# The last normalisation of a graph transformer layer: root on ScalarE and reciprocal on VectorE in place of GpSimd's power, one more output on ScalarE and GpSimd

## The chip, the cores and the metric

The kernel runs on the 8 cores of one Trainium2 chip. Each core computes 8 of the 64 graphs, with no traffic between cores. The metric is the device time of the slowest core, in microseconds (us): 415.55 us before the change, the median of 3 runs (415.03 to 416.06).

## The reference, cut to what matters

x has 64 graphs of 128 nodes and 512 features. The layer is h = relu(layernorm(x)); a masked attention from h to edges; a masked attention back to nodes; and a feed-forward block. All in float32. The end of it, and the only part that the change touches:

```python
h = jax.nn.gelu(_lin(node_features, ffn_w1, ffn_b1), approximate=False)
out = _ln(node_features + _lin(h, ffn_w2, ffn_b2), norm3_g, norm3_b)
# _ln: (x - m) / jnp.sqrt(v + LN_EPS) * g + b, mean and variance over the 512 features
x = x + out
```

## The kernel before, in words

A core handles its 8 graphs in 2 groups of 4 (`GROUPS`, `GB`); graph b of group g is written (g, b). A graph is one tile of 128 nodes by 512 features. Each float32 matmul with weights is done as three, with operands split in a high and a low part. Both groups pass through the two attentions, then both through the feed-forward block, 16 hidden slices (`FT`) of 128 features per group: TensorE makes a slice (`half`), ScalarE applies Gelu, VectorE splits it (`split`, L932 and L934), and TensorE adds its product with w2 into four PSUM banks, one per graph (`down`, L1016).

The order of the work is one list of steps, written out by hand in `attention_steps` and `ffn_steps`. Every engine walks the same list and takes the steps that are its own, so a step's place in the list sets its place in the engine's queue. Engines wait for each other by semaphores. SyncE issues all loads and stores in its own queue.

The down products of the last four slices (`LATE_DOWNS`) are kept back and done graph by graph (`late_down`, 12 matmuls a graph), so that the last normalisation of one graph runs while TensorE does the next. For graph (1, b):

- `add_res` (L939, VectorE): PSUM sum plus the prepared residual, into `n_row`.
- `stats` (L945) and `moments` (L952, VectorE): mean and variance in `mv_out`.
- `moments` on GpSimd: variance plus epsilon (L672), then to the power -0.5 (L674), in `rstd_out`.
- `centre` (L960, VectorE): (row - mean) times gain.
- `out`: row times `rstd_out` plus `x_res` (x and the shift, prepared long before). For the graphs in `SHARED_OUTS`, graphs 0 and 1 of group 1, ScalarE scales (L806) and GpSimd adds (L680); for all others VectorE does both in one product (L968). SyncE then stores the tile (L581).

In the list, `out` of graph b - 1 stands behind the moments of graph b and ahead of its centre; the last `out` is last of all. Group 0 is normalised in the same way, between the feed-forward slices of group 1, and with all four outputs on VectorE.

ScalarE's functions come from tables that are loaded automatically, ahead of the first function that the loaded one lacks.

Of the kernel before, what the change touches and what calls it, by code (L numbers as in the profile page):

```python
# [26 lines left out]
ACT = mybir.ActivationFunctionType  # L27
# [3 lines left out]
P = 128  # L31
# [6 lines left out]
GB = 4  # L38
# [24 lines left out]
SHARED_OUTS = tuple((GROUPS - 1, b) for b in range(GB - 2))  # L63
# [200 lines left out]
def ffn_steps():  # L264
# [41 lines left out]
    for b in range(GB):  # L306
        out.extend([("late_down", b), ("add_res", 1, b), ("stats", 1, b), ("moments", 1, b)])
        if b:
            out.append(("out", 1, b - 1))
        out.append(("centre", 1, b))  # L310
    out.append(("out", 1, GB - 1))
# [25 lines left out]
def build(nc, x, adj_by_layer, w, cols, bias_rows, n2, w1, w2, ffn_cols, ffn_rows, out):  # L337
# [10 lines left out]
    with ctx:  # L348
# [7 lines left out]
        ident, neg_half = sb("ident", [P, P]), sb("neg_half", [P, 1])  # L356
        w_hi = {k: sb(f"w_{k}_hi", [P, KT, D], F32R) for k in W_ORDER}
# [83 lines left out]
        s_bias_ev = sem("s_bias_ev")  # L441
# [144 lines left out]
        def _(pool):  # L586
            nc.gpsimd.memset(ident[:, :], 0.0).then_inc(s_ident0, 1)
            nc.gpsimd.memset(neg_half[:, :], -0.5).then_inc(s_ident0, 1)
            pool.wait_ge(s_ident0, 2)
# [37 lines left out]
            for step in steps:  # L627
# [35 lines left out]
                elif step[0] == "moments":  # L663
# [4 lines left out]
                    if (g, b - 2) in SHARED_OUTS:  # L668
                        pool.wait_ge(s_scaled, b - 1)
                    else:  # L670
                        wait_alone(pool, s_out, n - 1)
# [11 lines left out]
        def _(act):  # L683
# [66 lines left out]
            for step in steps:  # L750
# [50 lines left out]

                elif step[0] == "out" and step[1:] in SHARED_OUTS:
                    g, b = step[1:]
                    act.wait_ge(s_centred, g * GB + b + 1)
                    act.wait_ge(s_rstd_out, g * GB + b + 1)
                    nc.scalar.activation(n_row[g][b], n_row[g][b], ACT.Copy,  # L806
                                         scale=rstd_out[:, b % 2:b % 2 + 1]).then_inc(s_scaled, 1)

        @block.vector
        def _(dve):  # L810
# [65 lines left out]
            for step in steps:  # L876
# [76 lines left out]
                elif step[0] == "centre":  # L953
# [4 lines left out]
                    if n == 0:  # L958
                        dve.wait_ge(s_rows, 16 * 5)
                    nc.vector.scalar_tensor_tensor(n_row[g][b], n_row[g][b], mv_out[:, b % 2, 0:1], gain3,  # L960
                                                   ALU.subtract, ALU.mult).then_inc(s_centred, 1)
                elif step[0] == "out" and step[1:] not in SHARED_OUTS:
                    g, b = step[1:]
                    n = g * GB + b
                    dve.wait_ge(s_centred, n + 1)
                    dve.wait_ge(s_rstd_out, n + 1)
                    dve.wait_ge(s_xb, n + 1)
                    nc.vector.scalar_tensor_tensor(n_row[g][b], n_row[g][b], rstd_out[:, b % 2:b % 2 + 1], x_res[b],  # L968
                                                   ALU.mult, ALU.add).then_inc(s_out, 1)
# [198 lines left out]
```

## Time and profile before

| what | value |
|---|---|
| median of 3 runs | 415.55 us |
| the profiled execution | 414.85 us |
| its slowest core, core 6: span | 412.7 us |
| the spans of all cores | 408.7 to 412.7 us |
| TensorE busy | 394.9 us, 96% |
| VectorE, ScalarE, GpSimd busy | 242.8, 171.9, 124.7 us |
| last matmul ends | 405.5 us |
| last VectorE product (L968) | 409.24 to 409.99 us |

The profile is of one execution, on the slowest core. Busy time says how much an engine did, and what sets the time is read from the chain of waits, followed back from the last instruction: here TensorE nearly to the end, and behind it the normalisation of the last graph. In the rows below a time is from the span's start. In the timeline, the bracket behind an instruction tells how long the engine stood idle before it and what ended that. DVE is VectorE, ACT is ScalarE, POOL is GpSimd, PE is TensorE, SPq is SyncE's queue.

### The profile page before, as it was taken

To read this page: it belongs to the slowest core of one execution; us is meant where nothing else is said; L and a number is where in the kernel's file an instruction comes from. 1 tells how busy PE (TensorE), PEld (TensorE's weight loads), DVE (VectorE), ACT (ScalarE), POOL (GpSimd) and SP (SyncE) were. 2 spreads that over 40 slices of the span, in tenths; PEclk is the share of its full clock that TensorE was granted. 3 is DMA by queue.
4 is the path that set the end of the run, shared out by engine and by line. 5 is a ranking of instruction groups with operands and counts; after the bars stand their busy time and mean duration, and the time that the engine had idled before them with its cause. 6 is when DMAs were issued, how large, how long until landed. Compare 5 with 4: busy or idle time off the path is not lost.

```text
span 412.7 us, 5810 instructions; the slowest of 8 cores (408.7 to 412.7 us)
## 1 busy us (share of the span) xinstructions
PE 394.9 (96%) x2104; PEld 328.8 (80%) x2104; DVE 242.8 (59%) x417; ACT 171.9 (42%) x306; POOL 124.7 (30%) x169
## 2 busy tenths in 40 slices
PE   6799997999999999999999999999999999999993
PEld 5687886888888888887888888788888888888872
DVE  4622776652546669976457875763872856512165
ACT  3543557644245556865735666522421011111110
POOL 4510496222032225221001232003950119800015
PEclk9699998999999999999999999999999999999998
DMA  7996000030002324261112423325100013000002
GB/s 198 230 258 231 2 26 29 25 103 0 0 2 65 115 78 128 78 172 60 51 51 59 128 72 78 106 73 161 68 2 0 28 51 127 2 0 0 2 0 102
DMA packets 18315, 30.54 MB, mean 74 GB/s; under 512 B 2032, under 2 KB 4080, under 8 KB 18288
## 3 DMA queue, kind: packets, MB, share of 16 engines
q1 hardware_dynamic: 18288, 30.18, 24.8%
q8 instruction: 17, 0.28, 0.3%
q14 instruction: 10, 0.08, 0.1%
HBM read 27.03 MB, written 3.15 MB: 73 GB/s over the span
## 4 chain that ended last, share of the span: by engine, by line
PE 77%; DMA 7%; DVE 5%; POOL 4%; ACT 3%; issue 2%; SPq 1%; POOLq 0%; DVEq 0%
PE bank L1007 43%; PE bank L1016 20%; PE bank L1068 5%; DMA proj_q<-in_w_q 4%; PE bank L1046 4%; PE bank L1055 3%; DMA proj_ek<-in_w_q 3%; PE bank L976 2%; DVE prob L892 1%; ACT row L772 1%; DVE peak L890 1%; DMA x_row<-in_ffn_w 1%; DVE prob L887 1%; POOL ln_row L604 1%; POOL w_ev_lo L615 1%
## 5 line engine op out<-in xcount | busy, mean ns | idle before, releaser
L646 POOL TENSOR_TENSOR row<-row,h_row 128x256 f32<-128x256 f32 x32 | 23.9, 746 | 97.5 <-DVE row L906 97.4
L799 ACT ACTIVATE proj_k<-bank,bias_up 128x512 f32<-128x512 f32 x24 | 16.5, 688 | 82.0 <-PE bank L1007 82.0
L1007 PE MATMUL bank<-hT_hi,w_q_hi 128*128 128x512 f32 x96 | 39.4, 411 | 0.0
L932 DVE CAST act_hi<-proj_k 128x512 fp32r<-128x512 f32 x24 | 16.7, 695 | 37.8 <-PE bank L1016 37.4
L1007 PE MATMUL bank<-hT_hi,w_q_lo 128*128 128x512 f32 x96 | 37.7, 392 | 0.0
L1007 PE MATMUL bank<-hT_lo,w_q_hi 128*128 128x512 f32 x96 | 37.4, 390 | 0.0
L764 ACT ACTIVATE prob<-prob 128x512 f32<-128x512 f32 x32 | 20.1, 628 | 33.4 <-DVE prob L892 33.4
L753 ACT ACTIVATE probT<-bank 128x512 f32<-128x512 f32 x32 | 19.0, 595 | 21.8 <-PE bank L1055 21.8
L887 DVE TENSOR_TENSOR prob<-bank,mask 128x512 f32<-128x512 f32 x32 | 21.9, 685 | 10.3 <-PE bank L1046 10.3
L672 POOL TENSOR_SCALAR var_out<-mv_out 128x1 f32<-128x1 f32 x8 | 5.1, 634 | 73.6 <-DVE mv_out L952 73.6
L892 DVE TENSOR_TENSOR prob<-prob,peak 128x512 f32<-128x512 f32 x32 | 23.6, 736 | 1.1
L1055 PE MATMUL bank<-ident,prob 128*128 128x128 f32 x128 | 20.2, 280 | 2.9 <-ACT prob L764 2.7
L934 DVE TENSOR_TENSOR act_lo<-proj_k,act_hi 128x512 fp32r<-128x512 f32 x24 | 22.4, 934 | 0.8
L890 DVE TENSOR_REDUCE peak<-prob 128x4 f32<-128x512 f32 x32 | 22.0, 686 | 1.1
L900 DVE RECIPROCAL recip<-bank 128x4 f32<-128x4 f32 x32 | 5.5, 173 | 27.0 <-PE bank L1068 24.2
L1007 PEld LDWEIGHTS bank<-hT_hi,w_q_lo 128*128 128x128 f32 x96 | 18.0, 188 | 4.1
L1007 PEld LDWEIGHTS bank<-hT_lo,w_q_hi 128*128 128x128 f32 x96 | 18.1, 189 | 3.2
L1007 PEld LDWEIGHTS bank<-hT_hi,w_q_hi 128*128 128x128 f32 x96 | 18.1, 188 | 3.2
L1007 PE MATMUL bank<-hT_hi,w_k_hi 128*128 128x512 f32 x48 | 19.5, 407 | 0.5 <-ACT proj_k L729 0.5
L1055 PEld LDWEIGHTS bank<-ident,prob 128*128 128x128 f32 x128 | 14.3, 144 | 5.8 <-ACT prob L764 3.7
L1007 PE MATMUL bank<-hT_hi,w_k_lo 128*128 128x512 f32 x48 | 18.8, 391 | 0.0
L1007 PE MATMUL bank<-hT_lo,w_k_hi 128*128 128x512 f32 x48 | 18.7, 390 | 0.0
(192 smaller groups left out, 1071.1 us busy)
## 6 DMA issues: line engine op xcount, KB each, us to landing
x_row<-in_ffn_w SPq DMA_DIRECT2D x32, 256.0 KB, 2.6
h_row<-in_x SPq DMA_DIRECT2D x18, 256.0 KB, 2.7
val_v<-in_x SPq DMA_DIRECT2D x8, 256.0 KB, 3.3
x_row<-in_x SPq DMA_DIRECT2D x6, 256.0 KB, 3.8
proj_q<-in_w_v SPq DMA_DIRECT2D x4, 256.0 KB, 6.4
proj_ek<-in_w_q SPq DMA_DIRECT2D x1, 1024.0 KB, 11.1
val_ev<-in_w_k SPq DMA_DIRECT2D x1, 1024.0 KB, 15.3
proj_q<-in_w_q SPq DMA_DIRECT2D x1, 1024.0 KB, 17.2
```

The lines of the kernel that those rows point to most:

```text
L646: nc.gpsimd.tensor_tensor(dst, dst, parity_heads(h_row[b % 2][:, :], par), ALU.add).then_inc(s_add, 1)
L753: nc.scalar.activation(probT[:, :], ps_probT[:, :], ACT.Copy).then_inc(s_pt_evac, 1)
L764: nc.scalar.activation(prob[unit % 2][:, :], prob[unit % 2][:, :], ACT.Exp, scale=SCALE).then_inc(s_exp, 1)
L887: nc.vector.tensor_tensor(dst, src, mask[layer][:, v // 2, :].unsqueeze(1).broadcast_to([P, HU, P]), ALU.add).then_inc(s_masked, 1)
L890: nc.vector.tensor_reduce(peak[:, unit % 2, :], dst, AX.X, ALU.max).then_inc(s_peak, 1)
L892: nc.vector.tensor_tensor(dst, dst, peak[:, unit % 2, :].unsqueeze(2).broadcast_to([P, HU, P]), ALU.subtract).then_inc(s_shift, 1)
L932: nc.vector.tensor_copy(hi, act_f(f)).then_inc(s_act_hi, 1)
L934: nc.vector.tensor_tensor(lo, act_f(f), hi.bitcast(F32), ALU.subtract).then_inc(s_act, 1)
L1007: last = nc.tensor.matmul(ps_tile[n % 2][:, :], lhsT, rhs, start=(k == 0 and i == 0), stop=(k == KT - 1 and i == 2))
L1016: mm = nc.tensor.matmul(ps_down[b][:, :], a[:, b * P:(b + 1) * P], c[t], start=(start and i == 0), stop=(stop and i == 2))
L1055: last = nc.tensor.transpose(ps_probT[:, j * P:(j + 1) * P], prob[unit % 2][:, j * P:(j + 1) * P], ident[:, :])
L1068: last = nc.tensor.matmul(ps_av[par][:, j * HV:(j + 1) * HV], probT[:, j * P:(j + 1) * P], (val_ev if layer else val_v)[:, b, 2 * j + par, ...
```

## The change

For group 1 the two GpSimd instructions behind the moments go. ScalarE takes the square root of variance plus epsilon (`Sqrt` with a bias column `eps`) into `std_out`; VectorE takes the reciprocal into `rstd_out` in a new step `invert`, behind `centre`. Graph (1, 2) joins `SHARED_OUTS`: its output is scaled on ScalarE and added on GpSimd, and only graph (1, 3) keeps VectorE's product. In the list, every graph now has its whole sequence in one piece, its `out` directly behind `invert`. Group 0 keeps GpSimd's power. `eps` is filled at the start by one more memset on GpSimd, ahead of the identity matrix. ScalarE waits for the moments, and, so that no buffer of two is overwritten, for the reciprocal two graphs back; `invert` waits for the scaling two graphs back.

```diff
--- before.py
+++ after.py
@@ -60,7 +60,7 @@
 EARLY_UPS = 8
 LATE_DOWNS = 4
 LATE = GROUPS * FT - LATE_DOWNS
-SHARED_OUTS = tuple((GROUPS - 1, b) for b in range(GB - 2))
+SHARED_OUTS = tuple((GROUPS - 1, b) for b in range(GB - 1))
 WARM_UPS = 12
 PREPS = 2 * FT
 
@@ -304,11 +304,8 @@
         if g == 1 and t == GB + 4:
             out.extend([("shift_x", 1, b) for b in range(GB)])
     for b in range(GB):
-        out.extend([("late_down", b), ("add_res", 1, b), ("stats", 1, b), ("moments", 1, b)])
-        if b:
-            out.append(("out", 1, b - 1))
-        out.append(("centre", 1, b))
-    out.append(("out", 1, GB - 1))
+        out.extend([("late_down", b), ("add_res", 1, b), ("stats", 1, b), ("moments", 1, b), ("centre", 1, b),
+                    ("invert", 1, b), ("out", 1, b)])
     return out
 
 
@@ -354,6 +351,7 @@
 
 
         ident, neg_half = sb("ident", [P, P]), sb("neg_half", [P, 1])
+        eps, std_out = sb("eps", [P, 1]), sb("std_out", [P, 2])
         w_hi = {k: sb(f"w_{k}_hi", [P, KT, D], F32R) for k in W_ORDER}
         w_lo = {k: sb(f"w_{k}_lo", [P, KT, D], F32R) for k in W_ORDER}
         hT = [sb(f"hT_{part}", [P, KT, R], F32R) for part in ("hi", "lo")]
@@ -438,7 +436,7 @@
 
 
         s_const, s_ident0, s_ident, s_ones = sem("s_const"), sem("s_ident0"), sem("s_ident"), sem("s_ones")
-        s_bias_ev = sem("s_bias_ev")
+        s_bias_ev, s_std_out = sem("s_bias_ev"), sem("s_std_out")
         s_first = [sem(f"s_first{k}") for k in range(KT)]
         s_stage = [sem(f"s_stage{i}") for i in range(3)]
         s_hi, s_lo = {who: sem(f"s_hi_{who}") for who in HI_BY}, {who: sem(f"s_lo_{who}") for who in LO_BY}
@@ -586,7 +584,8 @@
         def _(pool):
             nc.gpsimd.memset(ident[:, :], 0.0).then_inc(s_ident0, 1)
             nc.gpsimd.memset(neg_half[:, :], -0.5).then_inc(s_ident0, 1)
-            pool.wait_ge(s_ident0, 2)
+            nc.gpsimd.memset(eps[:, :], LN_EPS).then_inc(s_ident0, 1)
+            pool.wait_ge(s_ident0, 3)
             nc.gpsimd.affine_select(out=ident[:, :], in_=ident[:, :], compare_op=ALU.not_equal, fill=1.0,
                                     base=0, pattern=[[-1, P]], channel_multiplier=1).then_inc(s_ident, 1)
 
@@ -660,15 +659,12 @@
                     g, b = step[1:]
                     pool.wait_ge(s_res_in[b], g * 16 + 16)
                     nc.gpsimd.tensor_tensor(x_res[b], x_res[b], shift3[:, :], ALU.add).then_inc(s_xb, 1)
-                elif step[0] == "moments":
+                elif step[0] == "moments" and step[1] == 0:
                     g, b = step[1:]
                     n = g * GB + b
                     wait_alone(pool, s_mv_out, n + 1)
                     wait(pool, s_rstd_out, n)
-                    if (g, b - 2) in SHARED_OUTS:
-                        pool.wait_ge(s_scaled, b - 1)
-                    else:
-                        wait_alone(pool, s_out, n - 1)
+                    wait_alone(pool, s_out, n - 1)
                     nc.gpsimd.tensor_scalar(var_out[:, :], mv_out[:, b % 2, 1:2], LN_EPS, None, ALU.add).then_inc(s_var_out, 1)
                     pool.wait_ge(s_var_out, n + 1)
                     nc.gpsimd.tensor_tensor(rstd_out[:, b % 2:b % 2 + 1], var_out[:, :], neg_half[:, :],
@@ -799,6 +795,15 @@
                         nc.scalar.activation(act_f(f), ps_tile[n % 2][:, :], ACT.Gelu,
                                              bias=bias_up[:, t:t + 1]).then_inc(s_gelu, 1)
 
+                elif step[0] == "moments" and step[1] == 1:
+
+                    n = GB + step[2]
+                    act.wait_ge(s_mv_out, n + 1)
+                    if step[2] == 0:
+                        act.wait_ge(s_ident, 1)
+                    act.wait_ge(s_rstd_out, n - 1)
+                    nc.scalar.activation(std_out[:, n % 2:n % 2 + 1], mv_out[:, n % 2, 1:2], ACT.Sqrt,
+                                         bias=eps[:, :]).then_inc(s_std_out, 1)
                 elif step[0] == "out" and step[1:] in SHARED_OUTS:
                     g, b = step[1:]
                     act.wait_ge(s_centred, g * GB + b + 1)
@@ -959,6 +964,13 @@
                         dve.wait_ge(s_rows, 16 * 5)
                     nc.vector.scalar_tensor_tensor(n_row[g][b], n_row[g][b], mv_out[:, b % 2, 0:1], gain3,
                                                    ALU.subtract, ALU.mult).then_inc(s_centred, 1)
+                elif step[0] == "invert":
+
+                    g, b = step[1:]
+                    dve.wait_ge(s_std_out, b + 1)
+                    if b >= 2:
+                        dve.wait_ge(s_scaled, b - 1)
+                    nc.vector.reciprocal(rstd_out[:, b % 2:b % 2 + 1], std_out[:, b % 2:b % 2 + 1]).then_inc(s_rstd_out, 1)
                 elif step[0] == "out" and step[1:] not in SHARED_OUTS:
                     g, b = step[1:]
                     n = g * GB + b
```

## Rows read from the trace of the kernel before

**Rows 1.** the list of cores; span, and mean granted TensorE clock
```profile
core 6: 412.7 us, clock 0.984
```

**Rows 2.** the chain of waits, last stretch: start us, us, what
```profile
394.19 11.35 PE bank L1016 x48
...
407.58 0.56 POOL var_out L672
...
408.18 0.55 POOLq L348
408.73 0.50 issue
```

**Rows 3.** timeline of SyncE's queue: start us, us, line, operation
```profile
410.06 0.33 SPq L581 DMA_DIRECT2D out<-row  x1
```

**Rows 4.** timeline of VectorE, 399 to 410 us: start, us, line, operation, tiles, [idle before]
```profile
399.00 0.75 DVE L960 SCALAR_TENSOR_TENSOR row<-row,mv_out,x_row 128x512 f32<-128x512 f32 x1
399.96 0.69 DVE L939 TENSOR_TENSOR row<-bank,row 128x512 f32<-128x512 f32 x1 [0.21 <-PE bank L1016]
...
401.58 0.18 DVE L952 BATCH_NORM_AGGREGATE mv_out<-st_out 128x2 f32<-128x6 f32 x1 [0.20 <-DVE st_out L945]
401.80 0.75 DVE L960 SCALAR_TENSOR_TENSOR row<-row,mv_out,x_row 128x512 f32<-128x512 f32 x1
402.76 0.69 DVE L939 TENSOR_TENSOR row<-bank,row 128x512 f32<-128x512 f32 x1 [0.21 <-PE bank L1016]
...
407.18 0.18 DVE L952 BATCH_NORM_AGGREGATE mv_out<-st_out 128x2 f32<-128x6 f32 x1 [0.20 <-DVE st_out L945]
407.31 0.75 DVE L968 SCALAR_TENSOR_TENSOR row<-row,rstd_out,val_v 128x512 f32<-128x512 f32 x1
407.98 0.75 DVE L960 SCALAR_TENSOR_TENSOR row<-row,mv_out,x_row 128x512 f32<-128x512 f32 x1
409.24 0.75 DVE L968 SCALAR_TENSOR_TENSOR row<-row,rstd_out,val_v 128x512 f32<-128x512 f32 x1 [0.51 <-DVE row L960]
```

**Rows 5.** groups by line, VectorE, 396 to 413 us: tiles and count | busy us, mean ns | idle
```profile
L945 DVE BATCH_NORM_STATS2 st_out<-row 128x6 f32<-128x512 f32 x4 | 2.8, 694 | 0.1
```

**Rows 6.** timeline of ScalarE: a small copy, the last Gelu, the last scaling
```profile
15.15 0.20 ACT L733 ACTIVATE ln_cur<-ln_next 128x8 f32<-128x8 f32 x1
...
394.22 0.69 ACT L799 ACTIVATE proj_k<-bank,bias_up 128x512 f32<-128x512 f32 x1 [2.11 <-PE bank L1007]
...
403.36 0.73 ACT L806 ACTIVATE row<-row,rstd_out 128x512 f32<-128x512 f32 x1 [2.06 <-POOL rstd_out L674]
```

**Rows 7.** timeline of ScalarE around its two table loads
```profile
0.72 1.28 ACT L686 ACT_TABLE_LOAD   x1 [0.72 <-PEq L1158]
6.73 0.81 ACT L686 ACTIVATE x_row<-x_row,ln_next 128x512 f32<-128x512 f32 x1 [4.73 <-POOL ln_next L606]
...
249.10 1.28 ACT L795 ACT_TABLE_LOAD   x1
250.40 0.63 ACT L795 ACTIVATE proj_k<-proj_k 128x512 f32<-128x512 f32 x1
```

**Rows 8.** timeline, a hand-over from VectorE to ScalarE
```profile
211.22 0.69 DVE L892 TENSOR_TENSOR prob<-prob,peak 128x512 f32<-128x512 f32 x1
...
211.95 0.63 ACT L764 ACTIVATE prob<-prob 128x512 f32<-128x512 f32 x1 [4.59 <-DVE prob L892]
```

**Rows 9.** timeline of VectorE, a reciprocal and the product that needs it
```profile
216.95 0.18 DVE L900 RECIPROCAL recip<-bank 128x4 f32<-128x4 f32 x1 [1.78 <-PE bank L1068]
217.24 0.42 DVE L906 TENSOR_TENSOR row<-bank,recip 128x256 f32<-128x256 f32 x1
```

**Rows 10.** timeline of GpSimd at the end
```profile
402.71 0.56 POOL L674 TENSOR_TENSOR rstd_out<-var_out,neg_half 128x1 f32<-128x1 f32 x1
403.23 1.30 POOL L680 TENSOR_TENSOR row<-row,val_v 128x512 f32<-128x512 f32 x1
```

**Rows 11.** timeline, a VectorE product beside a GpSimd addition
```profile
342.06 1.29 POOL L656 TENSOR_TENSOR row<-row,proj_k 128x512 f32<-128x512 f32 x1
...
342.19 1.72 DVE L968 SCALAR_TENSOR_TENSOR proj_q<-proj_q,rstd_out,val_v 128x512 f32<-128x512 f32 x1 [0.80 <-POOL rstd_out L674]
```


## The prediction

> **What bounds the kernel now.** I read the list of cores first: the slowest, core 6, spans 412.7 us [rows 1], and the whole profiled execution is 414.85 us, so 2.15 us lie around the span. The median of the runs shown is 415.55 us, 0.70 us more. Every saving below is therefore worked out on the trace and then taken off 415.55. The chain of waits comes second, because it tells what ends last. It is TensorE to 405.54 us, the last stretch of it the matmuls of L1016; then VectorE adds the residual and takes the statistics of graph 3, GpSimd adds epsilon (L672, 0.56 us) and takes the power (0.55 us and 0.50 us of issue), and VectorE's last product at 409.24 us closes [rows 2, 4]. The store of graph 3 is issued at 410.06 us [rows 3], after which nothing is computed. The change touches only what happens after TensorE has ended, and the pace at which VectorE follows TensorE in the last four graphs. So I read the timeline of VectorE there.
>
> A graph of group 1 is four VectorE instructions: add_res 0.69 us, statistics 0.69 us (the mean of all four is 694 ns [rows 5]), moments 0.18 us, centre 0.75 us. For graph 1 they run from 399.96 to 402.55 us, and graph 2 starts at 402.76 us: a pace of 2.80 us, which TensorE sets, and 0.21 us to spare [rows 4]. In the last graph the order differs: the output of graph 2 (L968, at 407.31 us) stands between the moments and the centre, which so starts at 407.98 us and not right behind the moments; behind it VectorE stands idle to 409.24 us for the power [rows 4].
>
> **What goes from the end.** The moments of graph 3 are out at 407.18 + 0.18 = 407.36 us, the last product starts 1.88 us later. In that stretch stand two GpSimd instructions with their hand-overs; beside them, hidden, lie L968 of graph 2 and the centre. After the change GpSimd's two go, and L968 of graph 2 leaves VectorE for ScalarE and GpSimd. The centre can then start right behind the moments, as it does for graph 0 at 399.00 us [rows 4].
>
> **What is added there.** A square root on ScalarE of 128x1. The trace has none; the nearest small one is the copy of 128x8 with 0.20 us, and the far end is a whole 128x512 activation with bias and scale columns, 0.81 us [rows 6, 7]. I take 0.3 us, near the small one. It starts 0.04 us behind the moments (VectorE to ScalarE: 211.22 + 0.69 to 211.95 us [rows 8]), so it is ready at 407.36 + 0.04 + 0.3 = 407.70 us, while the centre lasts to 408.15 us. It is hidden by the centre's 0.75 us; even at 0.81 us only 0.06 us would show. Then a reciprocal on VectorE: of 128x4 it took 0.18 us, and the product that needs it came 0.11 us later [rows 9]. Of 128x1 it may be less, hardly under 0.05 us; I take 0.17 us. Without anything else: centre to 408.15, reciprocal 408.18 to 408.35, product at 408.46 us instead of 409.24: 0.78 us saved.
>
> **What the reciprocal costs in the other graphs.** It stands behind each centre on VectorE, and behind it wait add_res of the next graph and all that follows. 0.03 us of hand-over and 0.17 us lie in the 0.21 us to spare, so alone it costs nothing; at 0.18 us plus 0.03 us the cover is just used up. It waits for the square root, which by the numbers above is there before the centre ends.
>
> **The first square root needs another table.** ScalarE has two table loads in the trace, for the first set and for Gelu, of 1.28 us each; the function started 1.30 us after its load. The first was done at 2.00 us while its own activation waited for data until 6.73 us, so a load doesn't wait for its function's data; the copies and identities since 249.10 us needed no further load [rows 7]. So there is one load more, right behind the last Gelu (394.22 + 0.69 = 394.91 us [rows 6]) until 396.2 us. The first moments come 0.04 us ahead of the first centre, at 398.96 us [rows 4]: hidden with 2.7 us to spare.
>
> **What moves next to each other: the part that costs.** Before, GpSimd's queue at the end held the power of graph 1 ahead of the addition of graph 0, which therefore ran at 403.23 us for 1.30 us, beside add_res and the statistics [rows 10]. Both of those kept their 0.69 us [rows 4, 5]. After, GpSimd only has the three additions, each behind the scaling of its graph. Let E be the end of a centre. Reciprocal to E + 0.20; ScalarE scales from E + 0.24 for 0.73 us [rows 6] to E + 0.97; hand-over of 0.09 us as from the power at 402.71 + 0.56 to the scaling at 403.36 us [rows 6, 10]; GpSimd adds from E + 1.06 to E + 2.36. The next centre comes at TensorE's pace: add_res starts 0.21 us behind E and the centre 1.84 us behind add_res (399.96 to 401.80 us [rows 4]), that is E + 2.05. So it meets the last 0.31 us of an addition. What a VectorE product does beside a GpSimd addition one pair of rows shows: the addition ran 342.06 to 343.35 us, the product started at 342.19 us and took 1.72 us instead of 0.75 us, ending 0.56 us behind the addition [rows 4, 11]. By that, the next centre ends at E + 2.36 + 0.56 = E + 2.92 instead of E + 2.80.
>
> From the end of centre 0 (399.00 + 0.75 = 399.75 us, no addition beside it) three such steps lead to 399.75 + 3 x 2.92 = 408.51 us. Reciprocal to 408.71, product at 408.82 us: 0.42 us ahead of 409.24. Bounds: 0.78 us if additions and centres don't meet, and a loss in the rivals below.
>
> The Trainium skill's page "SBUF — State Buffer", section "SBUF: two separate sides", says that an operation of VectorE with two SBUF inputs and one of GpSimd hold a shared port pair exclusively, for the whole instruction, and the other is fully blocked. The pair of rows above fits a block, except that the product needed only 0.56 us and not its 0.75 us behind the addition; taken literally it is the third rival.
>
> **The rest.** SyncE's queue keeps the order 0, 1, 2, 3. Graph 2's store now waits for GpSimd's addition, at about 405.59 + 2.36 = 407.95 us, instead of its product's end at 407.31 + 0.75 = 408.06 us [rows 4]: no later. The store of graph 3 follows it by 1.6 us, and what comes behind the last product (409.99 us to the end, 2.7 us) stays; if the two stores were to overlap, some 0.1 us. ScalarE's scaling of one graph ends at E + 0.97, well ahead of the next square root at about E + 2.0. Graphs of group 0 keep GpSimd's power. The new memset at the start stands ahead of the identity matrix on GpSimd; it can be 0.2 us at most, as the small copy was, and TensorE's first transposition waits anyhow for the first normalisation on ScalarE, 6.73 + 0.81 = 7.54 us [rows 7]. If that cover were gone it would cost those 0.2 us.
>
> **Rivals.**
> - No meeting: a faster hand-over or scaling lets each addition end before the centre. Saves 0.78 us, 414.8 us. For it: 0.31 us is little, and of the product's time some part is not access. Against: none of the four terms is likely to be half.
> - The whole product follows the addition: a step is 2.36 + 0.75 = 3.11 us, the product starts at 399.75 + 9.33 + 0.31 = 409.39 us, 0.15 us later than now: 415.7 us. For it: the rule named above. Against: 0.56 us in the one case seen.
> - The table load stands behind the wait for the moments of graph 0: 398.96 + 1.30 + 0.3 us, the reciprocal ends at about 400.77 instead of 399.95 us, and as nothing is to spare the 0.82 us stay: 415.55 - 0.42 + 0.82 = 415.95 us. Against: the load at 0.72 us, 6 us ahead of its function. The skill's page "ScalarE: Activation LUTs", section "What ACT_TABLE_LOAD costs", adds a drain of about 1.38 us to the load; by that this rival would be at 417.3 us. The trace's function came 1.30 us after the load's start, so I go by that.
> - Slower: GpSimd's additions stretch the centres in full. The place is centre 1, 2 and 3, the price 1.72 - 0.75 = 0.97 us each, less the 0.78 us: 415.55 + 2.91 - 0.78 = 417.7 us. It needs additions that start with the centre, some 1 us later in the cycle than I have them; it turns slower than before from a stretch of 0.26 us per centre. Speaks for it that there is nothing to spare in the cycle.
> - Faster by more than the forecast can hold: between moments and last product stand 0.75 + 0.17 us that can't go, so at most 0.9 us is to be had; more than that would be scatter of the runs (415.03 to 416.06 us).
>
> **Numbers.** Forecast 415.55 - 0.42 = 415.1 us, chance 0.50; no meeting 0.16; whole product 0.12; late table 0.07; slower 0.06; more than 0.3% faster by scatter or something unseen 0.09. A measurement of this kernel can tell about 0.3%, 1.25 us, from no change. Forecast, no meeting, whole product and late table all lie within it, less a little for scatter upwards: same 0.81, faster 0.10, slower 0.09. The range takes the first four cases, 414.8 to 415.95 us, and 0.5 us of scatter at the top, 0.9 us below (the runs before spread by 1.0 us): 413.9 to 416.4 us.
>
> **What would show it.** Table load directly behind the last Gelu, not behind 399 us. The centre of graph 3 starts within 0.05 us of its moments. Centres 1 to 3 take 0.8 to 1.0 us, those beside no addition 0.75 us. Square root under 0.3 us, reciprocal under 0.2 us. From the last moments to the last product 1.1 to 1.3 us instead of 1.88, but add_res of graph 3 starts some 0.2 us later than TensorE would allow. Wrong would be: centres that take over 1.1 us, a GpSimd addition under 1.1 us or over 1.6 us, or any stage before 394 us that differs between the two traces.

## The result and the profile after

The changed kernel took 413.96 us (median of 9 runs, 412.99 to 414.83) against 415.24 us (9 runs, 414.61 to 416.42) of the kernel before: ratio 0.9964, 95% interval 0.9951 to 0.9978, that is 0.9 to 2.0 us faster. The prediction said 415.1 us and no change that a measurement can tell. It is faster, by about 0.3%. In three more comparisons below the ratio was 0.9970, 0.9958 and 0.9963. The ratios, their 95% intervals and the means of spans leave out the executions in which one half of the chip ran at a lower granted clock, which the medians include, so a ratio need not be the quotient of the two medians beside it.

The page of the profile after, its span and its first line (busy us, share of the span, instructions):

```profile
span 411.6 us, 5812 instructions; the slowest of 8 cores (408.7 to 411.6 us)
...
PE 395.3 (96%) x2104; PEld 328.7 (80%) x2104; DVE 243.0 (59%) x420; ACT 175.2 (43%) x312; POOL 120.5 (29%) x163
```

The profiled execution took 413.64 us, 2.04 us around the span. TensorE is as busy as before; what differs is the end. Since the cores' spans scatter by 3 to 4 us within one execution, I compare stretches of one core. The timeline of VectorE after, graph 1 and graph 3 (start us, us, line, operation, tiles):

```profile
401.51 0.18 DVE L957 BATCH_NORM_AGGREGATE mv_out<-st_out 128x2 f32<-128x6 f32 x1 [0.20 <-DVE st_out L950]
401.73 0.76 DVE L965 SCALAR_TENSOR_TENSOR row<-row,mv_out,x_row 128x512 f32<-128x512 f32 x1
402.41 0.15 DVE L973 RECIPROCAL rstd_out<-std_out 128x1 f32<-128x1 f32 x1
402.69 0.69 DVE L944 TENSOR_TENSOR row<-bank,row 128x512 f32<-128x512 f32 x1
...
405.49 0.69 DVE L944 TENSOR_TENSOR row<-bank,row 128x512 f32<-128x512 f32 x1
...
407.11 0.18 DVE L957 BATCH_NORM_AGGREGATE mv_out<-st_out 128x2 f32<-128x6 f32 x1 [0.20 <-DVE st_out L950]
407.32 0.75 DVE L965 SCALAR_TENSOR_TENSOR row<-row,mv_out,x_row 128x512 f32<-128x512 f32 x1
407.99 0.15 DVE L973 RECIPROCAL rstd_out<-std_out 128x1 f32<-128x1 f32 x1
408.24 0.75 DVE L980 SCALAR_TENSOR_TENSOR row<-row,rstd_out,val_v 128x512 f32<-128x512 f32 x1
```

Beside [rows 4]: graph 1 keeps the pace of 2.80 us (402.69 to 405.49 us), and the reciprocal (L973) fits in. The new thing to see is that it starts at 402.41 us, while the centre at 401.73 us with its 0.76 us lasts to 402.49 us. In graph 3 the centre stands right behind the moments. From the end of the moments (407.29 us) to the last product (408.24 us) are 0.95 us; before, 1.88 us. From add_res of graph 3 to the last product it is 2.75 us against 3.68 us, and that on each of the 8 cores (2.75 or 2.76; before 3.68 on all).

ScalarE, the same view, last Gelu, table load and square roots:

```profile
394.16 0.69 ACT L795 ACTIVATE proj_k<-bank,bias_up 128x512 f32<-128x512 f32 x1 [2.11 <-PE bank L1019]
394.87 1.28 ACT L805 ACT_TABLE_LOAD   x1
398.93 0.30 ACT L805 ACTIVATE std_out<-mv_out,eps 128x1 f32<-128x1 f32 x1 [2.78 <-DVE mv_out L957]
399.85 0.73 ACT L811 ACTIVATE row<-row,rstd_out 128x512 f32<-128x512 f32 x1 [0.62 <-DVE rstd_out L973]
...
407.32 0.29 ACT L805 ACTIVATE std_out<-mv_out,eps 128x1 f32<-128x1 f32 x1 [1.14 <-DVE mv_out L957]
```

The load runs right behind the last Gelu and is done at 396.15 us, 2.7 us ahead of the first moments, as forecast from [rows 7]. A square root takes 0.30 us and starts 0.03 us behind the moments. Then GpSimd, with its three additions:

```profile
400.65 1.29 POOL L676 TENSOR_TENSOR row<-row,val_v 128x512 f32<-128x512 f32 x1 [41.18 <-ACT row L811]
403.45 1.28 POOL L676 TENSOR_TENSOR row<-row,val_v 128x512 f32<-128x512 f32 x1 [1.51 <-ACT row L811]
406.26 1.26 POOL L676 TENSOR_TENSOR row<-row,val_v 128x512 f32<-128x512 f32 x1 [1.52 <-ACT row L811]
```

And SyncE's queue, the store of graph 3:

```profile
409.06 0.33 SPq L579 DMA_DIRECT2D out<-row  x1
```

The addition at 400.65 us (L676) lasts to 401.94 us and so meets the centre of graph 1 at 401.73 us for 0.21 us; that centre took 0.76 us instead of 0.75. Counted from the centre's end (402.49 us), the addition ends 0.55 us earlier. The last store is issued 0.07 us behind the last product, as in [rows 3], and from the start of the last product to the end of the span the mean over the cores is 3.34 us against 3.33 us.

Two means over all 8 cores, of five profiled executions of the kernel before (one of them with the new tiles and memset, below) and of four of the changed kernel: the first scores are masked on VectorE at 41.75 and 41.56 us, and from there to add_res of graph 0 it is 354.36 and 354.45 us (single cores from 40.2 to 43.5 and from 353.1 to 356.2 us). With every kept trace of this case, six of kernels that are the kernel before up to this point and eleven that are the changed one, add_res of graph 0 starts at 396.07 and 396.03 us in the mean (standard errors 0.28 and 0.13). So the traces show one difference: 0.93 us in the last stretch.

### The profile page after: what moved, and what is told of

Read it like the earlier page. It is cut to its first block and busy times, and to the rows that moved or that the text cites. A ratio compares the mean times of both kernels' runs of the same rounds, so it can differ in the third digit from the quotient of the medians.

```text
span 411.5 us, 5812 instructions; the slowest of 8 cores (408.7 to 411.6 us)
## 1 busy us (share of the span) xinstructions
PE 394.6 (96%) x2104; PEld 327.9 (80%) x2104; DVE 242.7 (59%) x420; ACT 175.3 (43%) x312; POOL 119.9 (29%) x163
## 5 line engine op out<-in xcount | busy, mean ns | idle before, releaser
L768 ACT ACTIVATE row<-row,ln_row 128x512 f32<-128x512 f32 x16 | 13.0, 814 | 13.0 <-POOL ln_row L605 13.0
```

What stands on the lines that cost most here:

```text
L768: nc.scalar.activation(row[b][:, :], row[b][:, :], ACT.Identity, bias=ln_row[:, b, 1:2], scale=ln_row[:, b, 0:1]).then_inc(s_apply, 1)
```

## The experiments

The theory, called END: the 0.93 us at the end are the gain. Its rival, EARLY: something ahead adds to it. And within the end, three questions: do the two parts of the change add up, is the table load really hidden because of where it stands, and what does a VectorE product lose beside a GpSimd addition? In each experiment "to the last product" is counted on the trace, where it agrees to 0.02 us between cores.

**The changed kernel again** (no edit).

> The changed kernel once more, beside the kernel before. Theory END: the whole gain lies behind the last moments, where the traces show 0.93 us on each of the 8 cores (add_res of graph 3 to the last product 3.68 us before, 2.75 after), and all before add_res of graph 3 is the same; the rest of the first measured 1.28 us (0.35 us) is scatter. It expects a difference of 0.9 us, within 0.5 to 1.3 us. Theory EARLY: something ahead of the end (the shifted addresses, the new memset) gives some 0.35 to 0.5 us more. It expects 1.3 to 1.5 us again.

Measured: 413.86 us against 414.82, ratio 0.997 (0.995 to 0.9989); the stretch is 2.75 us again. The medians differ by 0.96 us, as END says; by the ratio it is 1.2 us, between the two theories. The mean of the 8 spans, averaged over the executions, fell by 1.05 us, with a standard error of 0.10.

**Only the new tiles and the memset.**

```diff
 # in the kernel before
+eps, std_out = sb("eps", [P, 1]), sb("std_out", [P, 2])
...
+nc.gpsimd.memset(eps[:, :], LN_EPS).then_inc(s_ident0, 1)
-pool.wait_ge(s_ident0, 2)
+pool.wait_ge(s_ident0, 3)
```

> The kernel before, with only the two new small tiles (so all later tiles lie at other addresses) and the new memset of eps at the start. END: no difference, within 0.2 us, and add_res of graph 0 to the last product as before (12.08 us). EARLY: 0.35 to 0.5 us faster, all of it ahead of add_res of graph 0.

Measured: 414.81 us against 414.82, ratio 0.9985 (0.9965 to 1.0005); mean of the spans 0.06 us up (error 0.13); the end as before, 3.68 us. The addresses and the memset give nothing that can be measured, which is END's forecast and not EARLY's.

**Root and reciprocal alone.** In the changed kernel:

```diff
-SHARED_OUTS = tuple((GROUPS - 1, b) for b in range(GB - 1))
+SHARED_OUTS = tuple((GROUPS - 1, b) for b in range(GB - 2))
...
-        out.extend([("late_down", b), ("add_res", 1, b), ("stats", 1, b), ("moments", 1, b), ("centre", 1, b),
-                    ("invert", 1, b), ("out", 1, b)])
+        out.extend([("late_down", b), ("add_res", 1, b), ("stats", 1, b), ("moments", 1, b)])
+        if b:
+            out.append(("out", 1, b - 1))
+        out.extend([("centre", 1, b), ("invert", 1, b)])
+    out.append(("out", 1, GB - 1))
```

> Root on ScalarE and reciprocal on VectorE, but graph 2's output stays on VectorE between the moments and the centre of graph 3. If the gain is the sum of GpSimd's part gone and the centre moved forward: the product of graph 2 is again 0.67 us in front of the centre, so the last product starts 3.42 us behind add_res of graph 3 (2.75 + 0.67), 0.26 us faster than before. Rival: the root alone is the gain, and the last product starts at 2.75 to 2.9 us.

Measured on the trace: 3.33 us, 0.35 us less than before (expected 0.26); mean of the spans down 0.48 us (error 0.12); 414.04 us against 414.82, ratio 0.9971 (0.9953 to 0.9989). The timeline of VectorE:

```profile
406.87 0.18 DVE L960 BATCH_NORM_AGGREGATE mv_out<-st_out 128x2 f32<-128x6 f32 x1 [0.20 <-DVE st_out L953]
407.00 0.75 DVE L983 SCALAR_TENSOR_TENSOR row<-row,rstd_out,val_v 128x512 f32<-128x512 f32 x1
407.67 0.74 DVE L968 SCALAR_TENSOR_TENSOR row<-row,mv_out,x_row 128x512 f32<-128x512 f32 x1
408.33 0.15 DVE L976 RECIPROCAL rstd_out<-std_out 128x1 f32<-128x1 f32 x1
408.58 0.75 DVE L983 SCALAR_TENSOR_TENSOR row<-row,rstd_out,val_v 128x512 f32<-128x512 f32 x1
```

The product of graph 2 at 407.00 us pushes the centre to 407.67 us, where it would have started at about 407.08, right behind the moments. It lasts to 407.75 us, 0.08 us beyond the centre's start, as the centre lasts 0.08 us beyond the start of the reciprocal (407.67 + 0.74 us, and 408.33). And the product began 0.05 us ahead of the end of the moments (407.05 us). So it delays the centre by 0.59 us and not by the 0.67 us between two starts that I had counted: 2.75 + 0.59 is the 3.33 us measured, within 0.01.

**Graph 2's output alone.** In the kernel before:

```diff
-SHARED_OUTS = tuple((GROUPS - 1, b) for b in range(GB - 2))
+SHARED_OUTS = tuple((GROUPS - 1, b) for b in range(GB - 1))
```

> GpSimd's power stays, only graph 2's output goes to ScalarE and GpSimd. The last product still waits for the power, so it starts 3.68 us behind add_res of graph 3 as before; but GpSimd's addition for graph 2 now stands behind the power of graph 3 and ends about 1.3 us behind it, 0.4 us behind the end of the last product. Its store comes first in SyncE's queue, so graph 3's store waits for it: slower than before by 0.4 to 0.8 us. Rival: sharing the output is worth something by itself (centre 0.67 us earlier): 0.3 us or more faster.

Measured: 415.42 us against 414.82, ratio 1.0009 (0.9987 to 1.003); mean of the spans up 0.67 us (error 0.12). On the trace, add_res of graph 3 to the last product 3.41 us, and from there to the end 4.46 us instead of 3.33: 0.86 us longer in all. The timeline of its last stretch:

```profile
409.37 0.75 DVE L960 SCALAR_TENSOR_TENSOR row<-row,mv_out,x_row 128x512 f32<-128x512 f32 x1
...
409.56 0.65 POOL L672 TENSOR_SCALAR var_out<-mv_out 128x1 f32<-128x1 f32 x1 [0.27 <-DVE mv_out L952]
...
410.29 0.57 POOL L674 TENSOR_TENSOR rstd_out<-var_out,neg_half 128x1 f32<-128x1 f32 x1
410.82 1.26 POOL L680 TENSOR_TENSOR row<-row,val_v 128x512 f32<-128x512 f32 x1
410.95 1.68 DVE L968 SCALAR_TENSOR_TENSOR row<-row,rstd_out,val_v 128x512 f32<-128x512 f32 x1 [0.82 <-POOL rstd_out L674]
```

Two things. GpSimd's addition for graph 2 stands behind the power of graph 3 and runs beside the last product, which takes 1.68 us. That is 0.93 of the 1.13 us by which the way from the last product to the end grew; my expectation had looked for the loss in SyncE's queue. Where the other 0.20 us lie isn't shown. And the power took 0.57 us here, against 0.92 us in the kernel before, on all 8 cores. There the centre ran beside it from 407.98 to 408.73 us [rows 4], as it had been pushed back by the product of graph 2. GpSimd's timeline in the kernel before, the powers of graph 2 and graph 3:

```profile
405.52 0.57 POOL L674 TENSOR_TENSOR rstd_out<-var_out,neg_half 128x1 f32<-128x1 f32 x1
...
408.22 0.92 POOL L674 TENSOR_TENSOR rstd_out<-var_out,neg_half 128x1 f32<-128x1 f32 x1
```

The first had no centre beside it, the second had. So the kernel before lost 0.35 us of the power to that meeting, and 0.27 us (3.68 less 3.41) of it reached the last product: the other 0.08 us went to the addition of epsilon ahead of it, which took 0.65 us beside the centre in this run, and 0.56 us in the kernel before [rows 2]. I had read it in the chain as 0.55 us of power and 0.50 us of issue [rows 2] and had taken all of it for the work. On the trace the end gets 0.35 us shorter by the one part and 0.86 us longer by the other, and 0.93 us shorter by both: the parts don't add up. With the power still on GpSimd, the shared addition queues behind it and falls on the last product; with the power gone, it ends ahead of that. Both runs keep the old order of the list; what the new order gives by itself wasn't tried.

**The table load behind the moments.** In the changed kernel, the waits ahead of the square root in the opposite order:

```diff
-act.wait_ge(s_mv_out, n + 1)
+act.wait_ge(s_rstd_out, n - 1)
 if step[2] == 0:
     act.wait_ge(s_ident, 1)
-act.wait_ge(s_rstd_out, n - 1)
+act.wait_ge(s_mv_out, n + 1)
```

> The changed kernel with the order of ScalarE's three waits ahead of the square root turned round, so that the table load stands behind the wait for the first moments. If the load is hidden only because it runs ahead of the moments, it now shows: load 1.28 us, the reciprocal of graph 0 ends 0.85 us later, add_res of graph 1 starts 0.85 us later; VectorE has 0.1 us a graph to make up, and meets the additions: last product 0.6 to 0.9 us later relative to add_res of graph 0 than in the changed kernel (11.15 us). Rival: the load still runs ahead of its function's waits; no difference.

Measured: 415.29 us against 415.44, ratio 0.999 (0.9969 to 1.0011): the gain is gone. On the trace 12.16 us from add_res of graph 0 to the last product, 1.00 us more than 11.15 (expected 0.6 to 0.9). The timeline around the load:

```profile
397.40 0.69 DVE L944 TENSOR_TENSOR row<-bank,row 128x512 f32<-128x512 f32 x1 [1.06 <-PE bank L1028]
...
399.31 1.28 ACT L805 ACT_TABLE_LOAD   x1 [4.15 <-DVE mv_out L957]
...
400.60 0.29 ACT L805 ACTIVATE std_out<-mv_out,eps 128x1 f32<-128x1 f32 x1
...
400.93 0.16 DVE L973 RECIPROCAL rstd_out<-std_out 128x1 f32<-128x1 f32 x1 [0.93 <-ACT std_out L805]
...
401.01 0.69 DVE L944 TENSOR_TENSOR row<-bank,row 128x512 f32<-128x512 f32 x1
...
401.99 1.29 POOL L676 TENSOR_TENSOR row<-row,val_v 128x512 f32<-128x512 f32 x1 [42.20 <-ACT row L811]
...
402.85 0.98 DVE L965 SCALAR_TENSOR_TENSOR row<-row,mv_out,x_row 128x512 f32<-128x512 f32 x1
```

The load starts at 399.31 us, behind the moments (to 399.21 us), and the reciprocal at 400.93 instead of about 399.9 us. The root starts 1.29 us behind the load. So add_res of graph 1 starts 3.61 us behind that of graph 0 and not 2.80: 0.81 us. From then on VectorE no longer waits for TensorE, and each centre meets 0.43 us of the addition (401.99 + 1.29 = 403.28 us): that of graph 1 takes 0.98 us and ends 0.55 us behind the addition. In graphs 1 and 2 the 0.23 us more fit into the time that VectorE had to spare, and the pace stays at 2.80 us; in graph 3, where nothing is to spare, they show as the other 0.19 us. So in the change the load is hidden by the order of three lines: with the moments' wait written first it ran ahead of that wait (394.87 us), with it written last it stood behind it. What would fit both is that the first wait goes with the function itself and the others stand ahead of the load; that reading wasn't tested further.

**How a product meets an addition.** In the changed kernel, ahead of each scaling, once with 128 and once with 512 columns:

```diff
 act.wait_ge(s_rstd_out, g * GB + b + 1)
+nc.scalar.activation(x_row[0][:, 0:128], x_row[0][:, 0:128], ACT.Copy).then_inc(s_dead, 1)
+act.wait_ge(s_dead, b + 1)
 nc.scalar.activation(n_row[g][b], n_row[g][b], ACT.Copy, scale=rstd_out[:, b % 2:b % 2 + 1])
```

> A copy of 128x128 on a dead tile ahead of each scaling on ScalarE: each GpSimd addition comes about 0.35 us later and ends about 0.56 us into the next centre (0.21 us in the changed kernel). Theory BLOCK (the product ends 0.55 us behind the addition, whenever it was issued): centres 1 to 3 take about 1.1 us, and add_res 0 to the last product 1.08 us longer than 11.15 us. Theory SHARE (both slow down while they overlap, the product to 0.44 of its speed): centres about 1.06 us, 0.9 us longer. Theory NONE (no contention here, the operands being others): centres 0.75 us, nothing longer.

> The same with a copy of 128x512, about 0.7 us: the addition ends about 0.93 us into the next centre. BLOCK: centres 1 to 3 about 1.48 us, add_res 0 to the last product 2.2 us longer than 11.15 us. SHARE: centres about 1.27 us, 1.5 us longer. NONE: nothing longer, until the scaling itself is late for the last square root.

These two were timed too seldom to compare whole kernels (one execution counts of each, 417.09 and 415.35 us), so they are read on the trace alone. Measured: add_res 0 to the last product 12.16 us (1.01 more than in the changed kernel) and 13.11 us (1.96 more). Additions and centres in the timeline with the short delay, graphs 0 to 2:

```profile
403.42 1.29 POOL L676 TENSOR_TENSOR row<-row,val_v 128x512 f32<-128x512 f32 x1 [41.53 <-ACT row L813]
...
404.15 1.10 DVE L967 SCALAR_TENSOR_TENSOR row<-row,mv_out,x_row 128x512 f32<-128x512 f32 x1
...
406.57 1.28 POOL L676 TENSOR_TENSOR row<-row,val_v 128x512 f32<-128x512 f32 x1 [1.86 <-ACT row L813]
...
407.07 1.33 DVE L967 SCALAR_TENSOR_TENSOR row<-row,mv_out,x_row 128x512 f32<-128x512 f32 x1
```

The same rows with the long delay:

```profile
400.98 1.28 POOL L676 TENSOR_TENSOR row<-row,val_v 128x512 f32<-128x512 f32 x1 [41.84 <-ACT row L813]
...
401.39 1.42 DVE L967 SCALAR_TENSOR_TENSOR row<-row,mv_out,x_row 128x512 f32<-128x512 f32 x1
...
404.44 1.28 POOL L676 TENSOR_TENSOR row<-row,val_v 128x512 f32<-128x512 f32 x1 [2.19 <-ACT row L813]
...
404.61 1.66 DVE L967 SCALAR_TENSOR_TENSOR row<-row,mv_out,x_row 128x512 f32<-128x512 f32 x1
```

In each pair take the end of the GpSimd row and that of the VectorE row behind it: 404.71 and 405.25, 407.85 and 408.40; 402.26 and 402.81, 405.72 and 406.27 us. The centre ends 0.54 or 0.55 us behind the addition, whenever it was issued and however much they overlapped (from 0.56 to 1.1 us). That is BLOCK, and it is the 0.56 us of [rows 11]. SHARE would have given the first long one 1.27 us; it took 1.42. And the remainder behind the addition would have shrunk with a longer overlap, which it didn't. My lengths of the later centres (1.1 and 1.48 us) were too short, since once VectorE is late add_res follows at once, without the 0.1 us or so of waiting for TensorE, and the centre is issued 0.2 us earlier; it ends at the same time all the same, so the sum still fits for the short delay (1.08 expected, 1.01 measured), and was 0.24 us too high for the long one.

**Last product and store in halves.** In the changed kernel, for the last graph only (shortened):

```diff
+for part in ((slice(0, D // 2), slice(D // 2, D)) if last else (slice(0, D),)):
+    nc.vector.scalar_tensor_tensor(n_row[g][b][:, part], n_row[g][b][:, part], rstd_out[:, b % 2:b % 2 + 1],
+                                   x_res[b][:, part], ALU.mult, ALU.add).then_inc(s_out, 1)
...
+# only for (g, b) == (GROUPS - 1, GB - 1)
+sp.dma_start(out_v[g, b, :, 0:D // 2], n_row[g][b][:, 0:D // 2]).then_inc(s_store[b], 16)
+wait_alone(sp, s_out, g * GB + b + 2 - g * len(SHARED_OUTS))
+sp.dma_start(out_v[g, b, :, D // 2:D], n_row[g][b][:, D // 2:D]).then_inc(s_store[b], 16)
```

> The changed kernel with graph 3's last product and its store cut in two halves of 256 columns, the first stored while the second is computed. The moving of 256 KB took about 0.65 us of the 2.0 us from issue to landing; half of it would land 0.3 us sooner, less 0.1 us for one more instruction: 0.2 us faster than the changed kernel, 1.1 us faster than before. Rival: stores are bound by their fixed part, and the second issue adds its own: same or 0.1 us slower than the changed kernel.

Measured: 413.73 us against 415.44, ratio 0.9952 (0.993 to 0.9973); mean of the spans down 1.28 us (error 0.15). On the trace the start of the last product to the end of the span is 3.30 us, only 0.04 us less than in the changed kernel, while the two products take 0.88 us together instead of 0.75:

```profile
408.37 0.88 DVE L987 SCALAR_TENSOR_TENSOR row<-row,rstd_out,val_v 128x256 f32<-128x256 f32 x2
408.93 0.33 SPq L580 DMA_DIRECT2D out<-row  x1
409.35 0.38 SPq L582 DMA_DIRECT2D out<-row  x1
```

The second half is issued at 409.35 us, 0.98 us behind the start of the first product; in the changed kernel the whole was issued 0.82 us behind it. So moving half as much lands 0.2 us sooner after its issue, and 0.16 us of that is spent ahead of it. The spans aren't all of it, though: the device time less the slowest core's span is 1.86 us in the mean here and 1.89 us in the second kernel with halves below (11 executions each, errors 0.02), against 2.03 to 2.19 us in every other series of this case (249 executions, mean 2.08, error 0.01). So the halves do give about 0.2 us, as expected, and most of it lies outside the spans, where no trace shows it. The median of a whole kernel is too coarse to show 0.2 us by itself.

**The kernel before as if it were new**, to see what a comparison gives by itself, and the changed kernel again.

> The kernel before, unchanged, run as if it were a new kernel, to see what the comparison itself gives. END (the gain is the 0.93 us at the end, and the rest of what was measured, 0.03 to 0.35 us, is the scatter of the slowest of 8 cores): difference 0 within 0.4 us, and the mean over the cores' spans the same within 0.2 us. If the comparison favours whatever kernel stands in the new one's place, this one is 0.3 us or more faster than itself.

> The changed kernel a third time. END: 0.93 us off the mean of the cores' spans, within 0.25 us; of the slowest core's time 0.6 to 1.4 us. EARLY: 1.3 us or more off both.

Measured: the unchanged kernel 415.16 us against 415.60 of itself, ratio 0.9987 (0.997 to 1.0005), mean of the spans 0.05 us up (error 0.17). Its medians differ by 0.44 us in favour of the newcomer, a little more than the 0.4 us allowed for, so by this run alone the comparison could be at fault. The changed one 413.90 us, ratio 0.9958 (0.9939 to 0.9978), mean of the spans down 1.22 us (error 0.18). That fits neither theory whole: END allowed 1.18 us for the mean and 1.4 us for the slowest core, where the medians differ by 1.70; EARLY wanted 1.3 us or more for both.

**No separate no-operation between statistics and moments**, in the changed kernel, and the same with the halves:

```diff
-wait(dve, s_rstd_out, n - 1)
-wait(dve, s_centred, n - 1)
-wait_alone(dve, s_bn_out, n + 1)
+if g:
+    dve.wait_ge(s_bn_out, n + 1)
+    dve.wait_ge(s_rstd_out, n - 1)
+    dve.wait_ge(s_centred, n - 1)
...
```

> The changed kernel, with VectorE's wait between statistics and moments of group 1 put on the moments instruction itself, without the separate no-operation. The 0.20 us between the two instructions should fall to the 0.04 us seen between moments and centre: 0.16 us off the last stretch (add_res of graph 3 to the last product 2.59 us). In graphs 0 to 2 VectorE starts the next graph when TensorE lets it, but its centre comes 0.16 us earlier in the cycle and so meets more of the addition ahead of it: it ends when the addition does plus 0.55 us, as now. So 0.16 us faster than the changed kernel in the last graph at most, nothing from the others. Rival: as every centre is bound by the addition, the last one too, the gain is nil.

> That and the last product and store in two halves. If both small gains add up: add_res of graph 3 to the end 0.16 + 0.03 us shorter than in the changed kernel; 1.1 us faster than before. If centre 3 is bound by the addition, 0.03 us and no more.

The timeline of VectorE in the first of them, graph 3:

```profile
405.88 0.69 DVE L950 BATCH_NORM_STATS2 st_out<-row 128x6 f32<-128x512 f32 x1
406.61 0.18 DVE L962 BATCH_NORM_AGGREGATE mv_out<-st_out 128x2 f32<-128x6 f32 x1
406.83 0.75 DVE L970 SCALAR_TENSOR_TENSOR row<-row,mv_out,x_row 128x512 f32<-128x512 f32 x1
407.49 0.16 DVE L978 RECIPROCAL rstd_out<-std_out 128x1 f32<-128x1 f32 x1
407.74 0.75 DVE L985 SCALAR_TENSOR_TENSOR row<-row,rstd_out,val_v 128x512 f32<-128x512 f32 x1
```

The moments start 0.04 us behind the statistics, and add_res of graph 3 to the last product is 2.59 us: the 0.16 us are there. The centres took 0.75 to 0.77 us, so they met no more of the additions than before; since the reciprocal and everything behind it come 0.16 us earlier too, the additions moved along, which my expectation had overlooked (it had each centre meet more of them). Whole kernels: 413.89 us, ratio 0.9967 (0.9947 to 0.9987), and with halves 413.75 us, ratio 0.9955 (0.994 to 0.997); mean of the spans down 1.34 and 1.35 us (error 0.14, 0.13). By the trace the second is the best kernel here (2.59 us and 3.26 us to the end, 0.24 us less than the changed kernel), and 0.2 us more outside the spans as said above; but the median, 413.75 us, is within the scatter of the changed kernel's (413.86 to 414.10 us).

**The unchanged kernel twice more, with the changed one between.**

> The kernel before, unchanged, once more in the new kernel's place. If the part of the measured gain above 0.93 us comes from the comparison, this comes out 0.2 to 0.6 us faster than itself again, with the mean of the cores' spans unchanged. If that part is real, it comes out within 0.2 us of itself.

> The changed kernel a fourth time, between two unchanged ones. END: its difference from the unchanged kernels in the same place is 0.9 us, within 0.5 to 1.3 us. EARLY: 1.3 us or more from them too.

> The kernel before, unchanged, a third time. 0.2 to 0.6 us faster than itself if the comparison gives that to any kernel in this place; within 0.2 us of itself if it doesn't.

Measured: 415.87 us (ratio 1.0009, 0.9984 to 1.0033; mean of the spans down 0.04 us, error 0.14) and 415.44 us (1.0001, 0.9978 to 1.0024; up 0.21 us, error 0.15) for the unchanged, against 415.69 us of itself; 414.10 us (0.9963, 0.9944 to 0.9981) for the changed, mean of the spans down 1.10 us (error 0.16). Over the three unchanged runs the medians differ by -0.44, +0.18 and -0.25 us and the means of the spans by +0.05, -0.04 and +0.21: no sign that the comparison favours the newcomer. Against the two unchanged kernels beside it the changed one is 1.3 and 1.8 us faster: at the upper end of what END expected or beyond it, and by the number what EARLY expected, though nothing ahead of the end shows a difference.

## Why the prediction missed

It said 0.42 us and a change that can't be told; the trace has 0.93 us, and in the four comparisons the medians differ by 1.0 to 1.7 us. The time, 413.96 us, is still at the lower edge of the range given, 413.9 to 416.4 us, but by luck: that end of the range was there for scatter, and 0.51 us of the difference is on every trace. Point by point:

- The square root is hidden by the centre: 0.30 us taken, 0.30 measured. The table load is hidden: held, and the rival of a late load, priced at 0.82 us more than the forecast, cost 1.00 us when forced.
- "The reciprocal to E + 0.20" (E is the end of a centre): **this step failed.** It counted 0.03 us of hand-over and 0.17 us of work behind the centre. The work was 0.15 to 0.16 us, but it starts 0.08 us before the centre's end, so it ends at E + 0.08. The overlap stood in the prediction's own rows: L968 at 407.31 us lasts to 408.06 us, and the next instruction starts at 407.98 us [rows 4]. Behind it the product came 0.10 us later. That is 0.14 us on the last chain.
- "The next centre ends at E + 2.92": the mechanism was right and its size off, mostly by the same 0.12 us. With the reciprocal at E + 0.08, the other terms (0.09 + 0.73 + 0.07 + 1.29 us, against 0.04 + 0.73 + 0.09 + 1.30 us assumed) lead to the addition's end at E + 2.26, and the 0.55 us behind it to E + 2.81 us, where TensorE's pace is 2.80 us. The centres met the additions for 0.2 us, not 0.31, and lost 0.01 us or nothing. The pace so stayed 0.12 us below the 2.92 us assumed; three times 0.12 us is 0.36 us; with the 0.14 us, 0.50 of the 0.51 us by which the last product came earlier than forecast.
- The rival "no meeting" came nearer with its 0.78 us, but its condition wasn't met: the additions do reach into the centres, by 0.2 us; it is only that this costs nothing. The rival of a whole product behind the addition fell: 0.55 us, not 0.75. The page "SBUF — State Buffer" of the Trainium skill, section "SBUF: two separate sides", says that of the two the one that comes second is blocked for the whole instruction of the other. The trace agrees in that the centre's end follows the addition's end whatever the overlap; it doesn't in that what is left behind it, 0.55 us, is 0.2 us less than the product alone.
- The slower rival, additions that stretch each centre, exists as a mechanism: with additions that start about 0.7 us later the centres took 1.42 to 1.66 us, and the end came 1.96 us later. In the change the additions come too early for it.
- "At most 0.9 us is to be had": by its own terms 1.88 - 0.92 = 0.96 us, and the end gave 0.93 us, so nearly all of it; the slowest core gave more than that. The sentence took for granted that all that isn't in the sum is scatter, and so left 10% for a measurable gain. A sum with a ceiling of 0.9 us and a bound of 1.25 us deserved more, as the interval of the first comparison (0.9 to 2.0 us) shows.

**What stays open.** 0.93 us is shown. The mean over the cores' spans fell by 1.05, 1.22 and 1.10 us in the three comparisons that have it (errors 0.10 to 0.18), 0.12 to 0.29 us more than that, which is no more than one or two of those errors. The medians of the slowest core fell by some 0.5 us more than 0.93. Most of that is spread between the cores: the slowest stood 1.34 us above the mean of its execution in the changed kernel (42 executions, error 0.05), and 1.81 us in the three unchanged runs (35 executions, error 0.17). Why the cores of the changed kernel lie closer together isn't known. The new tiles, the memset and the unchanged runs show no gain in the mean, but their errors of 0.13 to 0.17 us are as large as the rest that is to be explained, so they don't rule it out. The traces show no difference ahead of add_res of graph 0, but with single cores 3 us apart there they can't show one of a few tenths. Neither END nor EARLY has the whole of the difference, and where the rest comes from isn't settled.

## What to carry to other kernels

Where a chain of small instructions ends a kernel, add up starts and not durations: take each hand-over from a pair of rows, and look whether independent neighbours on one engine overlap. Before moving work to GpSimd, lay its instructions against VectorE's products in the cycle: here a meeting cost nothing until the addition's end plus 0.55 us passed the product's own end. Beyond that it first used up what VectorE had to spare in a turn, 0.2 us (0.23 us more per centre cost 0.19 us in all), and only then counted in every turn (the delayed scalings). And try the parts of such a change together, too: one alone lost 0.86 us on the trace, the other gained 0.35 us, and both together gained 0.93.

## What the runs showed of the hardware that I had not expected

- A VectorE product of 128x512 ends 0.54 to 0.56 us behind the end of the GpSimd addition that it meets, for overlaps from 0.2 to 1.2 us. Statistics and the sum with a PSUM operand kept their 0.69 us beside an addition.
- It goes the other way too: GpSimd's power of 128x1 took 0.92 us beside a centre and 0.57 us without, each on all 8 cores.
- Two VectorE instructions that don't depend on each other overlap by 0.07 to 0.08 us. Between statistics and moments, where one needs the other, the gap was 0.04 us with the wait on the instruction itself and 0.20 us with a separate no-operation.
- With several waits ahead of a ScalarE function that needs a new table, the order of the waits decided whether the load ran ahead of the data (394.87 us) or behind it (399.31 us); between the two lies 1.00 us on the trace.
- A last product and store of 256 KB cut in two halves gave 0.04 us inside the span and about 0.2 us in the device time outside the slowest core's span (1.88 us against 2.08).
